# A complex attention kernel: score products alternate between two 64-row halves, and the softmax of the step before is placed differently

### Which function is being tuned?

```python
for t in (r, i):  h_t = gelu(ln(x @ W1_t.T + b1_t)); s_t = (h_t @ W2_t.T + b2_t).reshape(B, 4, 512)
q, k, v (real, imaginary) = s @ W{q,k,v}.T + b      # 8 heads of 64 columns, 4 places per token
ar = qr.kr + qi.ki                                  # per token and head, a 4 x 4 matrix
ai = qi.kr - qr.ki
mag = sqrt(ar**2 + ai**2 + 1e-8) * 64**-0.5
w = softmax(mag, axis=-1)
out_r, out_i = w @ vr, w @ vi
...                                                 # output projections, interaction, measurement
```

### Which lines change?

The score loop takes two banks at a time, one for each head, and issues each matmul for the first head and then for the second, so that neighbouring matmuls use partitions 0 to 63 and 64 to 127. The squares and the reduced magnitudes are addressed to suit the new order of the banks. ScalarE takes the root after four v evictions, where it was two, and the exponential after six, where it was four. VectorE no longer makes all 16 turning copies ahead of the k_lo evictions: four of them stand ahead of each second eviction, and the two splits of the weights ahead of the last two evictions.

```diff
--- before.py
+++ after.py
@@ -697,18 +697,19 @@
 
                     pe.wait_ge(freed["dve"], done(j_o - 1, it, "dve"))
                     pe.wait_ge(s_nki, 2 * it + 2)
-                    for j in SJ:
-                        ps = take(j_s + j)
+                    for i in range(len(SJ) // HC):
+                        both = [take(j_s + HC * i + h) for h in range(HC)]
                         for x in range(2):
-                            gh = 2 * j + x
-                            h, g = gh // G, gh % G
-                            rows = slice(h * HD, (h + 1) * HD)
-                            out = ps[:, x * 2 * P:(x + 1) * 2 * P]
+                            g = 2 * i + x
                             for ri, ks in ((0, slice(KR_, NKI_ + 1)), (1, slice(KI_, KR_ + 1))):
-                                mm = three(nc, out, [t[rows, ri, g, :] for t in q_],
-                                           [t[rows, g, ks, :].rearrange("p s f -> p (s f)") for t in k_],
-                                           ri == 0, ri == 1)
-                        mm.then_inc(filled, 1)
+                                for nth, (a, b) in enumerate(((0, 0), (0, 1), (1, 0))):
+                                    for h, ps in enumerate(both):
+                                        rows = slice(h * HD, (h + 1) * HD)
+                                        mm = nc.tensor.matmul(ps[:, x * 2 * P:(x + 1) * 2 * P], q_[a][rows, ri, g, :],
+                                                              k_[b][rows, g, ks, :].rearrange("p s f -> p (s f)"),
+                                                              start=ri == 0 and nth == 0, stop=ri == 1 and nth == 2)
+                                        if x == 1 and ri == 1 and nth == 2:
+                                            mm.then_inc(filled, 1)
 
             pe.wait_ge(freed["act"], (STEPS + 1) * per["act"])
             weighted_sum(STEPS, 0, lambda j: banks[j])
@@ -736,9 +737,9 @@
                 it = c * NQ + q
                 act.wait_ge(s_bias, c + 1)
                 for j, (ri, n) in enumerate(VJ):
-                    if j == 2:
+                    if j == 4:
                         magnitudes(it)
-                    if j == 4:
+                    if j == 6:
                         exponentials(it)
                     act.wait_ge(filled, ring.filled(j, it))
                     nc.scalar.activation(vT[:, ri, :, n * 32:(n + 1) * 32],
@@ -761,7 +762,8 @@
                                          ACT.Identity).then_inc(s_hi, 1)
                 for j in SJ:
                     act.wait_ge(filled, ring.filled(j_s + j, it))
-                    nc.scalar.activation(sq[:, j // HB, 2 * (j % HB):2 * (j % HB) + 2].rearrange("p a r f -> p (a r f)"),
+                    a0 = j % HC * HB + j % HB // HC * 2
+                    nc.scalar.activation(sq[:, j // HB, a0:a0 + 2].rearrange("p a r f -> p (a r f)"),
                                          banks[ring.bank(j_s + j)][:], ACT.Square).then_inc(freed["act"], 1)
                     if last and j % 2 == 0 and SLOTS + j // 2 < len(VJ):
                         split_weights(c + 1, [SLOTS + j // 2])
@@ -791,7 +793,7 @@
                 nc.vector.tensor_tensor(dif[:], root[:], top[:].unsqueeze(2).to_broadcast([P, GH, N]),
                                         ALU.subtract).then_inc(s_dif, 1)
 
-            def softmax_b(it):
+            def softmax_weights(it):
                 dve.wait_ge(s_ex, it + 1)
                 nc.vector.tensor_reduce(den[:], ex[:], AX_X, ALU.add).then_inc(s_den, 1)
                 dve.wait_ge(s_den, it + 1)
@@ -801,12 +803,15 @@
                                         ALU.mult).then_inc(s_w, 1)
                 dve.wait_ge(s_w, it + 1)
 
-                for n in range(N):
-                    for m in range(N):
-                        ins = nc.vector.tensor_copy(wt[m * 32:(m + 1) * 32, :, n], w[n * 32:(n + 1) * 32, :, m])
-                        ins.then_inc(s_wt, 1)
+            def turn_weights(n):
+                for m in range(N):
+                    nc.vector.tensor_copy(wt[m * 32:(m + 1) * 32, :, n], w[n * 32:(n + 1) * 32, :, m]).then_inc(s_wt, 1)
+
+            def weights_hi(it):
                 dve.wait_ge(s_wt, N * N * (it + 1))
                 nc.vector.tensor_copy(wt_[0][:], wt[:]).then_inc(s_wthi, 1)
+
+            def weights_lo(it):
                 dve.wait_ge(s_wthi, it + 1)
                 nc.vector.tensor_tensor(wt_[1][:], wt[:], f32(wt_[0][:]), ALU.subtract).then_inc(s_wtlo, 1)
 
@@ -837,18 +842,27 @@
 
             def step(c, q, last):
                 it = c * NQ + q
+                def split(nth, j0, pr, ri, n, lo, hi):
+                    dve.wait_ge(s_hi, it * n_hi + nth + 1)
+                    nc.vector.scalar_tensor_tensor(out=lo, in0=banks[ring.bank(j0)][:, 0:TQ].rearrange("p (g t) -> p g t", t=32),
+                                                   scalar=bias[:, ri, pr, n:n + 1], in1=f32(hi),
+                                                   op0=ALU.add, op1=ALU.subtract).then_inc(freed["dve"], 1)
+
                 softmax_a(it)
-                softmax_b(it)
-                for i, (j0, pr, jobs) in enumerate(((j_k, 1, KJ), (j_q, 0, QJ))):
-                    for j, (ri, n) in enumerate(jobs):
-                        dve.wait_ge(s_hi, it * n_hi + i * len(KJ) + j + 1)
-                        cols = slice(n * 32, (n + 1) * 32)
-                        hi, lo = [k_[s][:, :, 1 - ri, cols] if pr == 1 else q_[s][:, ri, :, cols] for s in range(2)]
-                        nc.vector.scalar_tensor_tensor(out=lo, in0=banks[ring.bank(j0 + j)][:, 0:TQ].rearrange("p (g t) -> p g t", t=32),
-                                                       scalar=bias[:, ri, pr, n:n + 1], in1=f32(hi),
-                                                       op0=ALU.add, op1=ALU.subtract).then_inc(freed["dve"], 1)
-                    if pr == 1:
-                        expand(it)
+                softmax_weights(it)
+                for j, (ri, n) in enumerate(KJ):
+                    if j % 2 == 0:
+                        turn_weights(j // 2)
+                    if j == len(KJ) - 2:
+                        weights_hi(it)
+                    if j == len(KJ) - 1:
+                        weights_lo(it)
+                    cols = slice(n * 32, (n + 1) * 32)
+                    split(j, j_k + j, 1, ri, n, k_[1][:, :, 1 - ri, cols], k_[0][:, :, 1 - ri, cols])
+                expand(it)
+                for j, (ri, n) in enumerate(QJ):
+                    cols = slice(n * 32, (n + 1) * 32)
+                    split(len(KJ) + j, j_q + j, 0, ri, n, q_[1][:, ri, :, cols], q_[0][:, ri, :, cols])
                 if last:
 
                     dve.wait_ge(freed["dve"], done(j_o - 1, it, "dve"))
@@ -877,8 +891,9 @@
                     nc.vector.tensor_tensor(m2, m2, const.mask[:].unsqueeze(1).to_broadcast([P, GH * N // 2, 32]),
                                             ALU.mult).then_inc(s_msk, 1)
                     dve.wait_ge(s_msk, 2 * it + b + 1)
-                    nc.vector.tensor_reduce(magc[:, b * GH // 2:(b + 1) * GH // 2].rearrange("p a n -> p (a n)"),
-                                            m2, AX_X, ALU.add).then_inc(s_mag, 1)
+                    half = magc[:].rearrange("p (h g) n -> p h (g n)", h=HC)[:, :, b * HB * N:(b + 1) * HB * N]
+                    nc.vector.tensor_reduce(half, m2.rearrange("p (h a) t -> p h a t", h=HC), AX_X,
+                                            ALU.add).then_inc(s_mag, 1)
 
             chunk_bias(0)
             split_weights(0, range(len(VJ)))
@@ -889,7 +904,11 @@
             with dve.Fori(0, NQ) as q:
                 step(KD - 1, q, False)
             softmax_a(STEPS)
-            softmax_b(STEPS)
+            softmax_weights(STEPS)
+            for n in range(N):
+                turn_weights(n)
+            weights_hi(STEPS)
+            weights_lo(STEPS)
             expand(STEPS)
             dve.wait_ge(s_out, (STEPS + 1) * 16)
             outputs(0, STEPS * n_j, range(len(OJ)))
```

### What did one profiled run look like?

How to read it: one execution, slowest core, us unless ns; L and a number is a source line. 1 busy time by engine, 2 the same in 40 slices (tenths; PEclk the granted TensorE clock), 3 DMA queues, 4 the chain that set the end, 5 groups by cost and what they waited for, 6 DMA issues and landing times. The chain is left out here.

```text
span 1742.8 us, 27084 instructions
## 1 busy us (share of the span) xinstructions
PE 1513.5 (87%) x10113; PEld 1405.6 (81%) x10113; DVE 1049.7 (60%) x1537; ACT 821.2 (47%) x1287; POOL 244.2 (14%) x91
## 2 busy tenths in 40 slices
PE   6899899999999999996699999999998237776785
PEld 5799889999999999996598888888886236665674
DVE  5600266786687777676343343433432899999974
ACT  4322366565575565553343343423331666666522
POOL 2300022322222322223220020020000000000002
PEclk9999999999999999997799999999999568888777
DMA  6233200111110022000432332333130511111011
GB/s 206 106 111 136 87 38 24 60 61 48 60 60 24 24 96 97 24 24 25 121 101 69 86 109 66 80 96 97 49 116 29 197 52 49 54 54 60 6 54 48
DMA packets 56943, 126.56 MB, mean 73 GB/s; under 512 B 4864, under 2 KB 27712, under 8 KB 54720
## 3 DMA queue, kind: packets, MB, share of 16 engines
q1 hardware_dynamic: 54720, 117.55, 20.6%
q0 software_dynamic: 2176, 8.39, 1.3%
HBM read 75.07 MB, written 50.86 MB: 72 GB/s over the span
## 5 line engine op out<-in xcount | busy, mean ns | idle before, releaser
L68 PE MATMUL bank<-hT_hi,fold_hi 128*128 x768 | 222.3, 289 | 14.2 <-DVE k_lo L847 9.2
L69 PE MATMUL bank<-hT_lo,fold_hi 128*128 x768 | 218.3, 284 | 0.0
L70 PE MATMUL bank<-hT_hi,fold_lo 128*128 x768 | 218.2, 284 | 0.0
L68 PEld LDWEIGHTS bank<-hT_hi,fold_hi 128*128 128x128 f32 x768 | 148.2, 193 | 20.5 <-DVE k_lo L847 12.4
L68 PE MATMUL bank<-out_hi,woT_hi 128*128 128x256 f32 x512 | 150.4, 294 | 11.9 <-DVE out_lo L1133 7.8
L68 PE MATMUL bank<-intT_hi,attn_hi 128*128 128x512 f32 x384 | 150.8, 393 | 7.2 <-DVE attn_lo L1141 6.3
L69 PE MATMUL bank<-intT_lo,attn_hi 128*128 128x512 f32 x384 | 150.1, 391 | 0.0
L70 PE MATMUL bank<-intT_hi,attn_lo 128*128 128x512 f32 x384 | 149.9, 390 | 0.0
L69 PEld LDWEIGHTS bank<-hT_lo,fold_hi 128*128 128x128 f32 x768 | 148.5, 193 | 0.0
L70 PEld LDWEIGHTS bank<-hT_hi,fold_lo 128*128 128x128 f32 x768 | 148.3, 193 | 0.0
L69 PE MATMUL bank<-out_lo,woT_hi 128*128 128x256 f32 x512 | 146.2, 286 | 0.0
(11 more groups left out here) (225 smaller groups left out, 3945.6 us busy)
## 6 DMA issues: line engine op xcount, KB each, us to landing
attended<-oT SPq DMA_DIRECT2D x17, 1024.0 KB, 3.8
out_in<-attended SPq DMA_DIRECT2D x64, 256.0 KB, 6.9
states<-z_out SPq DMA_DIRECT2D x16, 1024.0 KB, 4.7
folded_weights<-fold_out SPq DMA_DIRECT2D x32, 384.0 KB, 2.3
carry<-folded_weights SPq DMA_DIRECT2D x32, 384.0 KB, 4.7
z_in<-states SPq DMA_DIRECT2D x5, 2048.0 KB, 7.8
carry<-states SPq DMA_DIRECT2D x3, 2048.0 KB, 8.0
int_rows<-in_L_rec_int_Wr POOLq DMA_DIRECT2D x4, 1024.0 KB, 5.7
```

Of the source, the lines that this page charges most:

```text
L68: nc.tensor.matmul(out, lh, rh, start=first, stop=False)
L69: nc.tensor.matmul(out, lh, rl, start=False, stop=False)
L70: return nc.tensor.matmul(out, ll, rh, start=False, stop=last)
```

### What were the times without the change?

| what | value |
|---|---|
| time, median of 3 | 1741.97 us (1739.88 to 1742.09) |
| profiled execution: its own time, its span | 1744.45 us, 1742.8 us |
| TensorE matmul (PE) busy | 1513.5 us, 87% |
| TensorE weight load (PEld) busy | 1405.6 us, 81% |
| VectorE (DVE) busy | 1049.7 us, 60% |
| ScalarE (ACT) busy | 821.2 us, 47% |
| GpSimd (POOL) busy | 244.2 us, 14% |

### What was expected?

The prediction took TensorE to set the pace in the attention stage. Gains of 13 steps x 3.6 us plus 3 x 1.5 us, about 51 us, gave 1691 us, with 1670 to 1716 us to hold it 8 times in 10.

### Did it help?

New time over old: 1.0563, so slower.

The changed kernel takes 1839.95 us (median of 4, 1838.48 to 1841.34) where the kernel before took 1742.03 us beside it (median of 4): a ratio of 1.0563, 95% interval 1.0544 to 1.0581. It is slower by 98 us. Its profiled execution has a span of 1839.2 us.

The account below looks back on a forecast made before the run.

Parts of the forecast that it names:

- The two row halves overlap: Attention scores: matmuls of different row halves run side by side, eight banks taking about 5.8 us, a gross gain of 5.3.
- The magnitudes: VectorE's six operations of 1.23 us; the first three, formerly hidden under the scores' second half, return about 1.5 us.
- The three steps that end a chunk: They also split new weights on ScalarE and VectorE between the squares; predicted to gain almost nothing, 3 x 1.5 us.
- The other 13 steps: Attention steps that do not end a chunk; predicted to gain 3.6 us each.
- the wait for the first k_lo: TensorE's wait in the kernel before, which the prediction said goes away with the change.
- The later copies: Copies ending about 4 us after the first k_lo delay splits, wT_lo and wT_hi; estimated a further 0.5 us a step.
- TensorE waits some 2 us for the weights: Predicted wait for the softmax weights that the weighted sum needs, replacing the wait for the first k_lo.
- The slower end: Scores: serial weight loads keep pairs from overlapping; later weights cost 1 us a step, 1758 us; slower overall given 0.05.

### Why was the prediction wrong?

The forecast was 1691 us and faster; the kernel takes 1839.95 us where the kernel before takes 1742.03. The main cause is the new place of VectorE's copies, which turn the softmax weights and now stand between its evictions of k (k_lo). It makes TensorE wait 4.7 us in every step and so lowers its clock for the work behind the wait: with the copies and splits alone put back ahead of the evictions, the kernel takes 1705.71 us, 0.9785 of the kernel before.

- *The two row halves overlap, and the scores of a step fall from 11.1 to about 5.8 us.* Right: they take 6.08 us instead of 11.32 in the step measured, and 5.94 us at full clock with the copies put back.
- *The magnitudes return about 1.5 us of it.* Right: VectorE's six operations now follow one another, 7.5 us from 777.63 to 785.14 us, and end 6.0 us after the scores instead of 4.6.
- *The three steps that end a chunk gain almost nothing, 1.5 us each in the sum.* About right: with the copies put back they take 37.0, 35.6 and 35.6 us, against 36.8 to 36.9 before.
- *The other 13 steps gain 3.6 us each.* This does not follow from the terms: 5.3 less 1.5 and 0.5 is 3.3 us, or 3.8 us if the wait for the first k_lo, 0.5 us, is counted as gone. The slip is worth 4 us at most and decides nothing. With the copies put back, so without the 0.5, the steps in which the clock held gain 3.9 us (32.8 instead of 36.7).
- *The later copies cost a further 0.5 us a step, and TensorE waits some 2 us for the weights.* Wrong in size: the wait is 4.7 us. The weighted sum needs the weights expanded in two parts, the low one (wT_lo) by GpSimd and the high one (wT_hi) by VectorE. The sum took wT_hi at the 2.82 us of its row in the kernel before. But that row stood where GpSimd was almost done with wT_lo; the change starts both within 0.3 us of each other, and wT_hi lasts 5.55 us. With GpSimd's operation cut to an eighth it lasts 2.53 us and the wait is 1.68 us, near the forecast's 2. The Trainium skill, "SBUF — State Buffer", section "SBUF: two separate sides", states that VectorE operations with two operands in SBUF and GpSimd operations that read SBUF take a shared port pair by an exclusive lock, and that the later one stops. This case's trace agrees: 5.55 us is nearly what is left of wT_lo (3.40 us) and the shortest wT_hi (2.28 us), and where wT_hi started first, wT_lo took 5.61 us instead of 3.64.
- *What was not in the sum at all: the clock.* The forecast priced the wait by its own length. Behind it the granted clock is 0.51 for some 14 us, and weighted sum and turn take 13.63 us instead of 7.27. That is 16 x 6.36 = 102 us by this step, and 101 us summed over all 16. With 36 discarded matmuls in each wait, and nothing moved forward, the clock is 1.00, the 7.28 us come back, and the kernel takes 1735.63 us, 104 us less. This is the step that turned the sign: with the clock kept the change is faster by 0.5%, although the weighted sum starts as late in the step as without the discarded matmuls. A wait of about the forecast's size was already enough to lose the clock: with the wait at 1.68 us it still fell, and the kernel took 1762.22 us (one run), slower than the kernel before. The Trainium skill, "TensorE: Matmul & The Clock Gate", section "Why this matters for your kernels", warns against longer idle gaps of TensorE between bursts of matmuls, because the clock falls back to half. This case's trace agrees for the changed kernel: 4.7 us idle, then 0.51. In the run with the short GpSimd operation it goes further than the page: a gap of 1.68 us, shorter than those it warns of, was followed by 0.50 too.
- *The slower end: no overlap, and later weights for 1 us a step, 1758 us.* The cause was the wrong one, since the pairs do overlap. With the placement alone and the scores in their old order the kernel takes 1953.09 us, 209 us more than the kernel before beside it (1743.67), where this sentence allowed 16.

The accounts agree. From 1839.95 us, filling the wait gives the clock back, 104 us (to 1735.63); putting the copies back instead gives 30 us more (1705.71). What is left, 38 us below the kernel before, is the alternation with the later root and exponential. Those two were not separated. Also open is what decides how long the clock stays low: with the scores in their old order it stayed low through them in 5 of 16 steps.

### What carries over to other kernels?

A wait of TensorE costs more than its length when the clock falls behind it: price the work that follows at both clocks before a short wait is accepted, and try to fill a wait that cannot be removed, which was worth 104 us here. When an operation is moved, its duration must be taken for its new neighbours: a VectorE operation with two operands in SBUF, started beside a GpSimd one, ran 5.55 us where it had run 2.82. A change of several parts is worth splitting: with the copies put back the rest earned 38 us, and the copies had lost 134.

### What did the runs show of the hardware?

Two 64-row matmuls on different partition halves, writing to different banks, ran side by side: a pair came every 0.12 us, as a single one had before, and a step's scores went from 11.32 to 6.08 us. VectorE's wT_hi and GpSimd's wT_lo, both reading SBUF, ran one after the other, and the one that started first kept its time: 5.55 us for wT_hi started 0.24 us behind, 5.61 us for wT_lo started 0.16 us behind. Once low, the clock stayed at 0.50 to 0.51 while TensorE was busy throughout: some 14 us in the changed kernel, and from about 590 to 629 us in the run with the old score order. A wait of only 1.68 us was followed by a fall too, 1.7 us after TensorE had started again in the step shown.
